# Edge sort: the larger keys made on GpSimd as sum less minimum, between two key buffers

## The diff under test

There are two key buffers, and stage s reads one and writes the other. VectorE writes the minima to the other buffer and then makes the mask; the maximum pass is gone. GpSimd adds both sides as 32-bit integers into a sum and subtracts the minima from it, which leaves the larger keys in the other buffer. ScalarE no longer copies the maxima; in the 45 stages with k < p it copies the first k and the last k keys of each group across. The key of the blanks is smaller, so that two of them add up without overflow.

```diff
-BLANK = 1.875 * 2.0 ** 120
+BLANK = 1.875 * 2.0 ** -56
...
-        key = early_sb("key", [EP, LINE])
-        key_max = early_sb("key_max", [EP, LINE // 2])
+        keys = [early_sb(f"keys{k}", [EP, LINE]) for k in range(2)]
+        key_sum = [early_sb(f"key_sum{k}", [EP, LINE // 2], I32) for k in range(2)]
+        key = keys[0]
...
+        def untouched(x, p, k):
+            groups = x.rearrange("p (g n) -> p g n", n=2 * p)
+            return groups[:, :, 0:k], groups[:, :, 2 * p - k:2 * p]
...
+        def kept_by(s):
+            return sum(k < p for p, k in stages[:s])
...
+            pool.wait_ge(keys_set, 2)
+            for s, (p, k) in enumerate(stages):
+                low, high_side = sides(keys[s % 2][:].bitcast(I32), p, k)
+                to_low, to_high = sides(keys[1 - s % 2][:].bitcast(I32), p, k)
+                both = pairs_of(key_sum[s % 2][:], p, k)
+                if s:
+                    pool.wait_ge(lows_set, s)
+                    pool.wait_ge(highs_set, s)
+                    pool.wait_ge(ends_kept, kept_by(s))
+                nc.gpsimd.tensor_tensor(both, low, high_side, ALU.add).then_inc(keys_added, 1)
+                pool.wait_ge(keys_added, s + 1)
+                pool.wait_ge(lows_set, s + 1)
+                if s:
+                    pool.wait_ge(compared, s)
+                nc.gpsimd.tensor_tensor(to_high, both, to_low, ALU.subtract).then_inc(highs_set, 1)
...
                 nc.scalar.activation(pairs_of(weight_low, p, k), low, ACT.Copy).then_inc(low_saved, 1)
-                act.wait_ge(lows_set, s + 1)
-                nc.scalar.activation(sides(key[:], p, k)[1], pairs_of(key_max[:], p, k), ACT.Copy
-                                     ).then_inc(highs_set, 1)
+                if k < p:
+                    act.wait_ge(lows_set, s)
+                    act.wait_ge(highs_set, s)
+                    act.wait_ge(ends_kept, kept_by(s))
+                    firsts, lasts = untouched(keys[s % 2][:], p, k)
+                    to_firsts, to_lasts = untouched(keys[1 - s % 2][:], p, k)
+                    nc.scalar.activation(to_firsts, firsts, ACT.Copy)
+                    nc.scalar.activation(to_lasts, lasts, ACT.Copy).then_inc(ends_kept, 1)
...
-                low, high_side = sides(key[:], p, k)
+                low, high_side = sides(keys[s % 2][:], p, k)
...
                 if s:
+                    dve.wait_ge(lows_set, s)
                     dve.wait_ge(highs_set, s)
+                    dve.wait_ge(ends_kept, kept_by(s))
+                nc.vector.tensor_tensor(sides(keys[1 - s % 2][:], p, k)[0], low, high_side, ALU.min
+                                        ).then_inc(lows_set, 1)
                 nc.vector.tensor_tensor(mask, low, high_side, ALU.is_gt).then_inc(compared, 1)
-                nc.vector.tensor_tensor(pairs_of(key_max[:], p, k), low, high_side, ALU.max)
-                nc.vector.tensor_tensor(low, low, high_side, ALU.min).then_inc(lows_set, 1)
```

More of the change, by code:

```diff
@@ L326, in nodes_and_sort @@
         low_saved = sem("low_saved")
+        ends_kept = sem("ends_kept")
+        keys_added = sem("keys_added")
         lows_swapped = sem("lows_swapped")
@@ L796, in _ @@
             by_word = pay[:].rearrange("p n (e w) -> p n e w", w=WORDS)
+            dve.wait_ge(lows_set, len(stages))
             dve.wait_ge(highs_set, len(stages))
-            bits = key[:, 0:N].bitcast(I32).rearrange("p (n e) -> p n e", e=PIECE)
+            dve.wait_ge(ends_kept, kept_by(len(stages)))
+            bits = keys[len(stages) % 2][:, 0:N].bitcast(I32).rearrange("p (n e) -> p n e", e=PIECE)
             nc.vector.tensor_scalar(row_int[:], bits, FIELD, P - 1, ALU.logical_shift_right, ALU.bitwise_and
```

## What the kernel has to compute

```python
hi = h[ei]
hj = h[ej]
x = jnp.concatenate((hi, hj, d2), axis=-1)
msg = jax.nn.silu(x @ mW1 + mb1)
msg = _layer_norm(msg, ln_g, ln_b)
msg = jax.nn.silu(msg @ mW2 + mb2)
agg = jax.ops.segment_sum(msg, ei, num_segments=h.shape[0])
```

## The kernel as it stood

| | us |
|---|---|
| time, median of 3 runs (lowest to highest) | 2565.94 (2563.83 to 2569.85) |
| the profiled execution's own time | 2565.64 |
| its span | 2563.9 |
| busy: PE / DVE / ACT / POOL | 1934.6 / 1876.9 / 1687.6 / 1572.0 |
| sort, first stage's mask to the first pass after it | 43.5 to 195.3 |

### One profiled run, no edit

The page is one execution under the profiler, slowest core; times in us unless marked ns, Lnnn a source line. Parts: engine busy times, 40 slices in busy tenths (PEclk is TensorE's granted clock), DMA queues, the critical chain, the costliest instruction groups (busy, mean ns, idle before and its releaser), DMA issues. The chain is left out here.

```text
span 2563.9 us, 56273 instructions
## 1 busy us (share of the span) xinstructions
PE 1934.6 (75%) x13310; PEld 1771.9 (69%) x13311; DVE 1876.9 (73%) x5582; ACT 1687.6 (66%) x3541; POOL 1572.0 (61%) x1690
## 2 busy tenths in 40 slices
PE   0000498004999999999999999999999969829980
PEld 0000387003999999999999999999998857719980
DVE  9996276023888888888888888888888737737766
ACT  5431021014999999999999999999998725418860
POOL 0006777746777777777777777777777416745660
PEclk9999999556999999999999999999999989959995
DMA  5000144004444443333344434434445564444548
GB/s 168 0 0 9 48 144 131 6 12 134 119 117 111 119 116 117 114 117 117 112 118 116 117 113 118 117 112 119 115 117 111 60 192 137 138 130 132 160 141 302
DMA packets 172180, 286.78 MB, mean 112 GB/s; under 512 B 36711, under 2 KB 95103, under 8 KB 171828
## 3 DMA queue, kind: packets, MB, share of 16 engines
q0 software_dynamic: 60672, 139.93, 19.8%
q1 hardware_dynamic: 102372, 137.91, 18.5%
q10 hardware_dynamic: 9040, 7.85, 1.0%
HBM read 222.33 MB, written 63.01 MB: 111 GB/s over the span
## 5 line engine op out<-in xcount | busy, mean ns | idle before, releaser
L1090 POOL DMA_INDIRECT landed<-b_rows,dst_row x838 | 815.5, 973 | 243.5 <-issue 230.4
L1222 PE MATMUL ps_z<-w_hi,t_hi 128*128 128x256 f32 x1676 | 547.4, 327 | 0.1
L1246 DVE TENSOR_TENSOR node_rows<-node_rows,ps_agg 126x256 f32 x838 | 350.3, 418 | 213.0 <-PE ps_agg L1209 211.4
L1223 PE MATMUL ps_z<-w_lo,t_hi 128*128 128x256 f32 x1676 | 468.9, 280 | 0.0
L1224 PE MATMUL ps_z<-w_hi,t_lo 128*128 128x256 f32 x1676 | 468.2, 279 | 0.0
L1130 ACT ACTIVATE rows<-rows,shift,rstd_m 128x256 f32<-128x256 f32 x838 | 455.4, 597 | 0.0
L1209 PE MATMUL ps_agg<-msgs,onehot 128*126 128x256 f32 x1676 | 430.4, 379 | 0.0
L481 POOL DMA_INDIRECT sorted_edges<-pay,place x245 | 241.0, 984 | 278.9 <-DVE place L828 199.3
L1148 ACT ACTIVATE t_hi<-ps_rt 128x512 fp32r<-128x512 f32 x419 | 250.2, 597 | 125.5 <-PE ps_rt L1197 125.0
L1222 PEld LDWEIGHTS ps_z<-w_hi,t_hi 128*128 128x128 f32 x1676 | 316.2, 189 | 12.6 <-DVE t_lo L1299 1.1
L1223 PEld LDWEIGHTS ps_z<-w_lo,t_hi 128*128 128x128 f32 x1676 | 315.9, 188 | 10.7
(11 more groups left out here) (318 smaller groups left out, 3774.8 us busy)
## 6 DMA issues: line engine op xcount, KB each, us to landing
onehot_t<-tile_words SPq DMA_DIRECT2D x209, 252.0 KB
x_e<-by_expert SPq DMA_DIRECT2D x56, 260.0 KB, 2.9
landed<-b_rows,dst_row POOLq DMA_INDIRECT x838
y_back<-y_rows SPq DMA_DIRECT2D x49, 252.0 KB
b_rows<-b_out SPq DMA_DIRECT2D x50, 126.0 KB
u_rows<-u_out SPq DMA_DIRECT2D x50, 126.0 KB
xh_rows<-xh_out SPq DMA_DIRECT2D x50, 126.0 KB
u_row_up<-u_rows SPq DMA_DIRECT2D x50, 126.0 KB
```

Source lines behind the costliest of these rows:

```text
L1090: nc.gpsimd.indirect_dma_start(landed[r % LAND][:, i, :], None, dram["b_rows"], bass.IndirectOffsetOnAxis(ap=dst_row[:, r, i:i + 1], axis= ...
L1222: pe.matmul(z, t_hi[:, k, i, c, :], w2_hi[:, c, :], start=(c == 0), stop=False)
L1223: pe.matmul(z, t_hi[:, k, i, c, :], w2_lo[:, c, :], start=False, stop=False)
L1246: nc.vector.tensor_tensor(sums, sums, ps_agg[r % 2][0:BIN, i * D:(i + 1) * D] .rearrange("p (o f) -> p o f", o=1), ALU.add).then_inc(added, 1)
```

## Measured

Run time went up by 0.99%.

The changed kernel takes 2591.62 us, median of 4 runs (2586.68 to 2597.89), against 2565.34 us of the kernel before in 4 runs (2563.83 to 2569.85). The ratio is 1.0099, 95% interval 1.008 to 1.0118: slower by 26.3 us. The profiled execution took 2586.68 us, its span 2584.6 us.

What follows compares the result with a forecast made beforehand. VectorE was taken to bound the sort; with turns a wide stage takes 3.8 us against 3.14, scaled to 0.6 us a mean stage, times 55 about 32 us more. Predicted 2596 us, range 2540 to 2630.

Steps and rivals of the forecast that it cites:

- What the sort gains or loses moves the end one for one: Sort, 151.8 us: GpSimd's scatters waited 199 us for its result, so its change moves the kernel's end nearly one for one.
- The change takes a pass of 0.60 us from VectorE and leaves about 2.4 us of work in a wide stage: Sort stage 512 wide, 3.14 us: without the maximum, one of five VectorE passes about 0.60 us apart, about 2.4 us remain.
- GpSimd takes 1.2 us for an operation 512 wide: GpSimd's add and subtract in each sort stage: 1.2 us taken for 512 elements, between 0.84 at least and 1.6 us.
- The two engines take turns: Sort stages: VectorE's minimum and comparison and GpSimd's two operations, all reading two SBUF tiles, exclude each other; thought the likelier case.
- A wide stage of 1.2 + 2.4 + 0.2 = 3.8 us: Sort stage 512 wide, if the engines take turns: 3.8 us against 3.14 before.
- 0.6 us more in the mean stage: Sort: the wide stage's growth scaled by 2.76/3.14 to the mean stage, 0.6 us, times 55 about 32 us more.
- The way to the other side: Sort: engines overlap freely, GpSimd operation 1.0 to 1.1 us, wide stage 2.5, kernel about 2536; faster by over 0.2%: 0.32.
- ScalarE's copies of the ends lie off the path: Sort stages: ScalarE's copy of the larger keys becomes two short copies of the ends, off the path; no time given.

## Afterwards

### Why the prediction was right

The forecast was 2596 us in a range of 2540 to 2630, slower at a chance of 0.63; measured were 2591.6 us. Main cause: VectorE's minimum and comparison, with two SBUF inputs each, and GpSimd's add and subtract exclude each other, so a 512-wide stage is a chain of all four (add 1.26, minimum 0.55, comparison 0.60, subtract 1.12, handoff to the next add 0.13 us), 3.66 us where VectorE's five passes took 3.14. With the higher keys copied to PSUM, so that these passes have one SBUF input, the sort fell from 173.3 to 140.2 us and the kernel to 2559.0 us, though GpSimd did the same work.

- **What the sort gains or loses moves the end one for one.** Right. The sort grew by 21.5 us in the profiled runs and their spans by 20.7. The medians differ by 26.3 us, within an interval of 20.5 to 30.3. In the runs of all kernels here the part behind the sort, whose work none of them changed, took 2365 to 2377 us, which is why a shift of a few us in one run says nothing.
- **The change takes a pass of 0.60 us from VectorE and leaves about 2.4 us of work in a wide stage.** Too small by 0.24 us: five passes at 0.60 us make 3.0 us, not the 3.14 that the stage lasted. The two predicated copies already stood 0.72 us apart in the kernel before (168.41 and 169.13 us below), as the second waits for the first. The change adds a second such gap: the mask is now made directly ahead of the copy that reads it. With VectorE's maximum in GpSimd's place the sort took 158.6 us in the change's order of passes and 151.8 us with the mask first. In the changed kernel VectorE's four passes take 2.65 us, and its minimum stands still behind the add for about 1.04 us more. It could have begun later by most of that time and ended no later, so the 0.24 us should cost the changed kernel nothing; that is read from the rows and not tested.

```profile
168.41 0.69 DVE L791 COPY_PREDICATED banks<-swap,banks 128x512 f32<-128x512 int32 x1
...
169.13 0.70 DVE L793 COPY_PREDICATED banks<-swap,banks 128x512 f32<-128x512 int32 x1
```

- **GpSimd takes 1.2 us for an operation 512 wide.** Right in size, in part by luck: the value was picked between 0.84 and 1.6 us, bounds stretched from a pass of 128 elements with one input. With no turn to wait for, the add took 1.04 to 1.27 us and the subtract 1.26 to 1.29 us. The Trainium skill ("GPSIMD Engine Reference", section 3.1) has 4497 ns for a two-input fp32 add of 2048 elements; scaled to 512 that is an estimate of 1.12 us, and this case's 1.04 to 1.27 us, in whole numbers, agrees.
- **The two engines take turns.** Right, and the step on which the sign hung. No row of the kernel before showed it. Add and subtract on tiles that nobody else touches, put into the kernel before, lengthened its sort from 151.8 to 199.2 us; memsets of 0.95 us in the same places left it at 151.8; and with one input of VectorE's passes in PSUM, its minimum took 0.69 us beside an add. So it is GpSimd's reading that stands against VectorE's second SBUF input, not its being busy or its writing. The Trainium skill ("SBUF — State Buffer", section "Who interferes with whom") says the same, and its section "Summary: rules for kernel authors" that the one to issue second fully blocks: the minimum behind an add took 1.72 us, the add behind a minimum 1.78 us instead of 1.04 to 1.26, so the trace agrees.
- **A wide stage of 1.2 + 2.4 + 0.2 = 3.8 us.** Near the 3.66 us measured, but partly by luck. The sum put one GpSimd operation ahead of VectorE's four passes and left the subtract out. In the trace the subtract is in the chain, and VectorE's two predicated copies run beside it. The sum came near because the two are about as long: 1.25 us from the comparison's end through the subtract to the next add, 1.34 us from the first copy's start to the next minimum.
- **0.6 us more in the mean stage.** The term that was most mis-sized: it grew by 0.39 us (21.5 / 55). A wide stage grew by 0.52 us and not by 0.66. And the difference was scaled with the stage's whole time, 0.88, while it shrinks faster: +0.25 us at 256 wide (2.05 against 1.80), +0.39 at 384, +0.52 at 512, and +0.34 at 510, where the add is the quick one of 1.04 us. The forecast added 32 us for it (its own sum gives 2598 us, not 2596), and the sort grew by 21.5 us. The median of the runs rose by 26.3 us, 4.8 more than the sort of the profiled run explains, and by that much the forecast looks better than its sum was.
- **The way to the other side: free overlap, a wide stage of 2.5 us, 2536 us.** It lay outside the stated range, and it didn't come, as there was no free overlap. Even with the turns gone the kernel took 2559 us with its extra copy, a stage 510 wide 2.84 us.
- **ScalarE's copies of the ends lie off the path.** Right. With two buffers, these copies, and the maximum on VectorE, mask first, the kernel stood at 0.9992 of before (0.9982 to 1.0001). In the changed kernel each add starts 0.12 to 0.14 us after the subtract ahead of it, so nothing waited for the ends.

### What to carry to other kernels

In these runs work handed from VectorE to GpSimd ran beside it only if GpSimd's part didn't read SBUF while VectorE's had two SBUF inputs; where it does, add up the two engines' operations instead of taking the longer chain, or move one of VectorE's inputs to PSUM, which was worth 33 us here at the price of a ScalarE copy. A pass stretched from 0.69 to 1.7 us with no wait named in the profile, ending just behind an instruction of GpSimd, is how such a turn looks. On VectorE, put another pass between one that writes a mask and the one that waits for it: 0.12 us each, 6.8 us over 55 stages.

### What the runs showed beyond that

- A prefix scan on VectorE stands still as well: `piece_ends<-pieces`, 50 elements, took 0.26 us before the change and 1.13 us in the changed kernel, where GpSimd's first add ran beside it. Most of that was hidden, as the passes behind it waited for TensorE in the kernel before; the sort began 0.15 us later (43.67 against 43.52).

```profile
38.71 1.04 POOL L499 TENSOR_TENSOR key_sum<-keys 128x512 int32<-128x512 int32 x1 [34.21 <-DVE keys L757]
38.74 1.13 DVE L762 TENSOR_TENSOR_SCAN piece_ends<-pieces 128x50 f32<-128x50 f32 x1
```

- The time of GpSimd's add depends on the form of its rows: at 508 to 512 elements 1.03 to 1.04 us where single elements alternate (k = 1) and in the one stage with p = k = 2, 1.13 to 1.14 us in the other stages with k = 2, and 1.25 to 1.27 us at longer runs. Why wasn't tried.
- A wait of a VectorE pass on the one directly ahead showed as 0.72 us from start to start instead of 0.60. By the Trainium skill ("VectorE: DVE Perf Modes", section "The DRAIN you can't avoid") a semaphore after each pass costs nothing extra in a chain of copies; for a predicated copy that waits for its mask the measurement decides, 158.6 us of sort against 151.8 for the same passes in another order.
